# Shifted scores 24 steps behind the scores in place of 32, in an attention block on one core

## The chip, the cores and the metric

One core of one Trainium2 chip runs the whole program. The metric is device microseconds of one execution, the median over the runs. TensorE (PE) multiplies, VectorE (DVE) reduces, ScalarE (ACT) computes exponentials and copies results out of PSUM, GpSimd (POOL) splits numbers into a high and a low part, and SyncE (SP) starts nearly all DMAs.

## The reference

A transformer block with a conditioned LayerNorm over 8 batches of 512 positions, width 256, 16 heads of 16, MLP width 1024, float32. Cut to what matters:

```python
xn = modulate(layernorm(x), shift_a, scale_a)        # shift and scale from cond @ wt_attn
q, k, v = heads(xn @ wq + bq), heads(xn @ wk + bk), heads(xn @ wv + bv)
scores = einsum('bhqd,bhkd->bhqk', q, k) / sqrt(16)
out = einsum('bhqk,bhkd->bhqd', softmax(scores), v)
x = x + (out @ wo + bo)
x = x + gelu(modulate(layernorm(x), shift_f, scale_f) @ w1 + b1) @ w2 + b2
```

## The kernel before

Attention comes first for all 8 batches, then the MLP for all 8. Precision is kept by splitting every operand into a high and a low float32r part and multiplying the three larger products.

A **unit** is 4 heads of one batch, so a batch has 4 units and the kernel 32. For one unit the kernel does this:

1. SP copies the parts of q and k into `q_stack` and `k_stack` of the unit (`load_stacks`, 12 DMAs of 64 KB, line 296), so that one matmul of 48 rows gives the product of the split numbers.
2. PE computes 16 tiles of scores with queries on the partitions (`score_matmul`, L919), and DVE reduces each tile to the row's negated maximum (L740).
3. PE turns the maxima (`turn_max`, L887), ACT and DVE split them (`m_hi` L491, `m_lo` L636), and SP copies the two parts into two more rows of `q_stack` (`load_max`, L302, 2 DMAs).
4. PE computes 16 tiles again, now with keys on the partitions and with the maxima as two more rows, so the result is already score minus maximum. These are the **shifted scores** (`shifted_matmul`, L934). They alternate between two PSUM banks, and ACT takes each through the exponential into `probs` (L483).
5. PE sums values weighted by probabilities after every fourth tile (`sum_values`, L907, 4 matmuls into bank `pv`), four sums to a unit. ACT copies `pv` out (`take_pv`, L467), PE turns it (`turn_pv`, L896), and DVE divides by the row sums into `attn` (L643 and L647).

The order of all this is written out by hand. Each engine runs the same loops: over batches `i`, **steps** `g` (0 to 3, one for each unit `s = 4i + g` whose scores are made) and **slots** `t` (0 to 15, one tile each). In slot t of a step PE does score tile t of unit s and shifted tile t of unit s - 2, so the shifted scores are 32 slots behind. I write (g, t) for slot t of step g. At fixed slots the rest of the batch is done through one shared PSUM bank, `work`: the projections of q and k (`project_qk`), of v (`project_v`), the turned normalised input of the next batch (`turn_x`), the turned attention output of the batch before (`turn_attn`, L874) and its output projection (`project_out`, L834). ACT and DVE pick these up at the same slots.

Engines meet at semaphores, and each runs its own instructions strictly in the written order. PE's score tile n waits until DVE has reduced tile n - 3, its shifted tile n until ACT has taken tile n - 2. The first score of a step waits for the 12 copies of its unit (`stack_in`), the first shifted tile of a unit for its two rows of maxima (`max_in`). SP has one step's work at a time: in step s it issues `load_stacks` of unit s + 1, which waits until the shifted scores of unit s - 3 are done and POOL has split q and k, and then `load_max` of unit s - 1, which waits for `m_lo`.

The first batch (i = 0) is written out, the next six are a loop, and the last batch and the **drain** (i = 8: shifted scores of the last two units with no scores beside them) are written out again. In the first two steps there are scores only, and PE fills gaps with multiplications of no use (`keep_warm`, L848).

Of the kernel before, what the change touches and what calls it, by code (L numbers as in the profile page):

```python
# [16 lines left out]
def cond_transformer_block(nc, x, cond, ln1_w, ln1_b, ln2_w, ln2_b, wq, bq, wk, bk, wv, bv, wo, bo,  # L17
# [31 lines left out]
    LAG = 2  # L49
# [5 lines left out]
    TV = 8  # L55
# [3 lines left out]
    with ExitStack() as ctx:  # L59
# [134 lines left out]

        def steps(i):

            return UB if live(i, B) else UB - 1
# [54 lines left out]
        def _(sp):  # L252
# [173 lines left out]
        def _(act):  # L426
# [42 lines left out]
            def batch(i):  # L469
                for g in range(steps(i)):  # L470
                    s = UB * i + g
                    for t in range(TILES):
                        kt, _, _, h = prob_tile(t)
                        if live(s - LAG, UNITS):
                            u = s - LAG
                            wait(act, shifted_ok, TILES * u + t + 1)
                            if t % G == 0:
# [14 lines left out]
                        if t == 2 and live(s - 3, UNITS):  # L492
                            take_pv(s - 3)
# [6 lines left out]
                        if live(i + 1, B):  # L500
                            if (g, t) in ((1, 8), (1, 12)):
                                take_x(i + 1, int((g, t) == (1, 12)))
                            if (g, t) in ((2, 8), (2, 12)):
                                take_qk(i + 1, int((g, t) == (2, 12)))
                        if live(i - 1, B) and (g, t) in ((3, 0), (3, 8)):
                            take_attn(i - 1, int((g, t) == (3, 8)))
# [69 lines left out]
        def _(dve):  # L576
# [154 lines left out]
            def batch(i):  # L731
                for g in range(steps(i)):
                    s = UB * i + g
                    for t in range(TILES):
# [11 lines left out]
                        if t == 5 and live(s - 1, UNITS):  # L746
                            take_max(s - 1)
                        if t == TV + 1 and live(s - 3, UNITS):
                            take_pv(s - 3, (g + 1) % UB, i if g == 3 else i - 1)
# [15 lines left out]
                        if live(i - 1, B):  # L765
                            if (g, t) in ((3, 1), (3, 9)):
                                take_attn(i - 1, int((g, t) == (3, 9)))
                            if (g, t) in ((3, 5), (3, 13)):
                                take_x1(i - 1, int((g, t) == (3, 13)))
                        if live(i - 1, B) and (g, t) == (2, TILES - 1):  # L770
# [54 lines left out]
        def _(pe):  # L825
# [58 lines left out]
            def turn_max(u, slot):  # L884
                wait(pe, max_ok, TILES * (u + 1))
                wait(pe, attn_ok, u - 2)
                pe.transpose(turn[0:TILES, 0:P], neg_max[:, slot, :], ident[:, :]).then_inc(max_turned, 1)  # L887

            def turn_pv(u):
                wait(pe, pv_sb_ok, u + 1)  # L890
                if live(u + LAG, UNITS):
                    wait(pe, m_lo_ok, u + LAG + 1)
# [278 lines left out]
```

## Time and profile before

The time is 747.78 us, the median of 3 runs (746.67 to 751.06). The profiled execution took 746.4 us, of which the span of the core's instructions is 744.4 us.

| engine | busy, us | share of the span |
|---|---|---|
| PE, matmuls | 705.9 | 95% |
| DVE | 487.8 | 66% |
| ACT | 446.5 | 60% |
| POOL | 273.4 | 37% |

| stretch | from, us | to, us |
|---|---|---|
| set-up, weights, first projections | 0 | 36.1 |
| steps 0 and 1, scores only | 36.1 | 72.5 |
| scores and shifted scores together, 30 steps | 72.5 | 525 |
| drain | 525 | 547 |
| MLP | 547 | 744.4 |

Busy time of PE is modelled from pipelined matmuls, so 95% does not say that PE computes at its peak. It says that PE is seldom without an instruction to run. A wait of PE is read from the bracket at the end of a row, "[idle before <-releaser]". The granted clock is the share of full speed that PE was given: 1.00 is 2.4 GHz, 0.50 is 1.2 GHz.

### The profile page before, as it was taken

How to read it: one execution, taken by the hardware profiler on the slowest of the kernel's cores; microseconds unless marked ns; L12 is line 12 of the kernel's file. 1: busy time of each engine (PE TensorE's matmuls, PEld its weight loads, DVE VectorE, ACT ScalarE, POOL GpSimd, SP SyncE). 2: the span in 40 equal slices, each digit the busy share in tenths (PEclk: the TensorE clock that was granted, in tenths of full speed). 3: DMA queues.
4: the chain of work that ended last, by engine and by line, in shares of the span. 5: the costliest groups of instructions: out<-in, count | busy, mean ns of one | idle time of the engine just before them, and what ended most of it. 6: DMA issues, size and time to landing. Idle time of an engine off the chain costs nothing.

```text
span 744.4 us, 14203 instructions
## 1 busy us (share of the span) xinstructions
PE 705.9 (95%) x4320; PEld 439.9 (59%) x4320; DVE 487.8 (66%) x937; ACT 446.5 (60%) x830; POOL 273.4 (37%) x234
## 2 busy tenths in 40 slices
PE   7899989999999999999999999999999999999997
PEld 7866434445444454444544545434368999999996
DVE  4166587887888887788788788778423545355510
ACT  2211577766767775776777676677864444455442
POOL 2662206306215221520620612220043666556653
PEclk8665799999999998999999999999999999999999
DMA  9322331122212221122212221120000000000001
GB/s 308 99 54 64 123 78 46 45 65 61 48 43 57 61 55 43 43 58 63 51 43 54 61 58 43 47 69 17 2 2 1 29 29 0 28 28 28 28 1 57
DMA packets 25144, 38.95 MB, mean 52 GB/s; under 512 B 6646, under 2 KB 10012, under 8 KB 25116
## 3 DMA queue, kind: packets, MB, share of 16 engines
q1 hardware_dynamic: 22876, 32.82, 17.1%
q10 hardware_dynamic: 2240, 5.77, 2.0%
q8 instruction: 16, 0.26, 0.2%
q14 instruction: 12, 0.10, 0.0%
HBM read 8.67 MB, written 4.19 MB: 17 GB/s over the span
## 4 chain that ended last, share of the span: by engine, by line
PE 83%; DVE 7%; ACT 4%; issue 3%; SPq 1%; POOL 1%; DMA 1%; DVEq 0%; ACTq 0%
PE pv L907 15%; PE shifted L934 14%; PE work L834 14%; PE scores L834 12%; PE scores L919 7%; PE shifted L1098 6%; DVE neg_max L740 4%; PE pv L1098 3%; PE scores L1098 3%; ACT probs L483 3%; PE turn L896 2%; PE work L874 1%; PE turn L887 1%; SPq L296 1%; DVE at_lo L622 1%
## 5 line engine op out<-in xcount | busy, mean ns | idle before, releaser
L740 DVE TENSOR_REDUCE neg_max<-scores 128x1 f32<-128x512 f32 x512 | 329.7, 681 | 104.0 <-PE scores L919 102.8
L483 ACT ACTIVATE probs<-shifted 128x512 f32<-128x512 f32 x496 | 271.2, 598 | 92.9 <-PE shifted L934 89.4
L934 PE MATMUL shifted<-q_stack,k_stack 50*128 50x512 f32 x496 | 199.3, 467 | 16.4 <-ACT probs L483 15.4
L919 PE MATMUL scores<-k_stack,q_stack 48*128 48x512 f32 x512 | 195.6, 470 | 5.7 <-DVE neg_max L740 2.9
L934 PEld LDWEIGHTS shifted<-q_stack,k_stack 50*128 50x128 f32 x496 | 81.3, 188 | 155.5 <-ACT probs L483 133.2
L907 PE MATMUL pv<-probs,v_ones 128*32 128x512 f32 x1024 | 139.0, 615 | 1.5 <-ACT probs L483 1.5
L419 POOL TENSOR_TENSOR q_stack<-probs,q_stack 128x512 fp32r<-128x512 f32 x64 | 82.8, 1298 | 99.8 <-ACT probs L559 94.7
L556 ACT ACTIVATE q_stack<-scores,b_now 128x512 fp32r<-128x512 f32 x64 | 44.1, 690 | 87.0 <-PE scores L834 86.9
L919 PEld LDWEIGHTS scores<-k_stack,q_stack 48*128 48x128 f32 x512 | 80.0, 192 | 15.3 <-DVE neg_max L740 8.9
L328 POOL TENSOR_TENSOR rstd<-mean_var,eps 128x4 f32<-128x4 f32 x16 | 3.2, 201 | 167.5 <-DVE mean_var L586 167.5
L342 POOL TENSOR_TENSOR q_hi<-q_lo,zero 128x512 fp32r<-128x512 f32 x16 | 16.6, 1038 | 98.8 <-ACT q_lo L446 98.5
L595 DVE TENSOR_SCALAR xhat<-resid,mean_var,rstd 128x256 f32 (+1 forms) x36 | 36.6, 1078 | 24.3 <-POOL rstd L330 24.3
L1098 PE MATMUL shifted<-w_hi,q_stack 128*128 128x256 f32 x256 | 51.1, 283 | 0.1
L357 POOL TENSOR_TENSOR v_ones<-v_next,v_ones 128x256 f32<-128x256 f32 x32 | 20.5, 644 | 77.4 <-PE pv L907 75.7
L559 ACT ACTIVATE probs<-scores,b_now 128x512 f32<-128x512 f32 x64 | 43.6, 682 | 0.0
L1098 PEld LDWEIGHTS shifted<-w_hi,q_stack 128*128 128x128 f32 x256 | 42.0, 191 | 1.9 <-POOL q_stack L419 0.6
L834 PE MATMUL scores<-k_stack,w_hi 128*128 128x512 f32 x128 | 40.7, 399 | 1.6 <-DVE k_stack L793 1.6
L907 PEld LDWEIGHTS pv<-probs,v_ones 128*32 128x32 f32 x1024 | 20.3, 108 | 36.9 <-issue 29.3
L1098 PE MATMUL shifted<-w_lo,q_stack 128*128 128x256 f32 x128 | 36.2, 283 | 0.0
L446 ACT ACTIVATE q_lo<-work,qk_bias_now 128x512 f32<-128x512 f32 x16 | 11.0, 688 | 37.8 <-PE work L834 27.8
L1098 PE MATMUL pv<-w_hi,q_stack 128*128 128x256 f32 x128 | 28.2, 283 | 0.0
L1098 PE MATMUL scores<-w_hi,q_stack 128*128 128x256 f32 x128 | 28.1, 282 | 0.0
(171 smaller groups left out, 1199.7 us busy)
## 6 DMA issues: line engine op xcount, KB each, us to landing
q_stack<-q_hi SPq DMA_DIRECT2D x128, 64.0 KB, 2.3
k_stack<-k_hi SPq DMA_DIRECT2D x128, 64.0 KB, 2.2
q_stack<-q_lo SPq DMA_DIRECT2D x64, 64.0 KB, 2.3
k_stack<-k_lo SPq DMA_DIRECT2D x64, 64.0 KB, 2.2
out_dram<-resid ACTq DMA_DIRECT2D x8, 512.0 KB, 2.7
probs<-in_L_cond_w_dram SPq DMA_DIRECT2D x2, 1024.0 KB, 9.8
resid<-in_x_dram SPq DMA_DIRECT2D x1, 2048.0 KB, 8.0
resid<-in_x_dram SPq DMA_DIRECT2D x1, 1536.0 KB, 15.2
```

The source lines that it names most:

```text
L357: pool.tensor_tensor(rows[:, :, 0:HD], v, one_each, ALU.mult).then_inc(v_ok, 1)
L419: pool.tensor_tensor(h_lo[:, f % HB, :], h_full[:, f % HB, :], h_hi[:, f % HB, :].bitcast(F32), ALU.subtract).then_inc(h_lo_ok, 1)
L483: act.activation(probs[:, kt % 2, h, :], ring[t % len(ring)][:, :], ACT.Exp, scale=float(HD) ** -0.5).then_inc(exp_ok, 1)
L556: act.activation(h_hi[:, f % HB, :], scores[f % 2][:, :], ACT.Gelu, bias=b1_now[:, par, f:f + 1]).then_inc(h_hi_ok, 1)
L559: act.activation(h_full[:, f % HB, :], scores[f % 2][:, :], ACT.Gelu, bias=b1_now[:, par, f:f + 1]).then_inc(h_ok, 1)
L595: last = dve.tensor_scalar(xhat[:, t, :], resid[:, one(b), t, :].rearrange("p b d -> p (b d)"), mean_var[:, t, 0:1], rstd[:, t:t + 1], ALU ...
L740: dve.tensor_reduce(neg_max[:, g % 2, col:col + 1], scores[bank_of(TILES * g + t)][:, :], AX.X, ALU.max, negate=True).then_inc(max_ok, 1)
L834: last = pe.matmul(dst, left[a], right[b], start=(k == 0), stop=(k == n - 1))
L907: last = pe.matmul(pv[VW * h:VW * h + VW, :], v_ones[:, kt, VH * (G * unit + h):VH * (G * unit + h) + VW], probs[:, kt % 2, h, :], start=( ...
L919: pe.matmul(scores[bank_of(n)][:, :], q_stack[rows, g, pair, P * qt:P * qt + P], k_stack[rows, g, pair, :], start=True, stop=True).then_in ...
L934: pe.matmul(ring[t % len(ring)][:, :], k_stack[rows, slot, pair, P * kt:P * kt + P], q_stack[rows, slot, pair, :], start=True, stop=True). ...
L1098: last = pe.matmul(acc, (h_hi, h_lo)[a][:, f % HB, P * t:P * t + P], (w2_hi, w2_lo)[b][:, f, :], start=(f == 0 and n == 0 and t % 2 == 0), ...
```

## The change

Shifted tile t - 8 of unit s - 1 is now made in slots 8 to 15, and tile t + 8 of unit s - 2 in slots 0 to 7 (`late`). So a unit's shifted scores begin in slot 8 of the next step and are 24 slots behind. Everything that depends on them is moved:

- The four sums of a unit move from slots 6, 10, 14 and 2 to 14, 2, 6 and 10.
- ACT's copy of `pv` moves from slot 2 to 10, `turn_pv` from 8 to 14, and DVE's division from 9 to 15 (`TV`), one step earlier than before.
- DVE takes `m_lo` at slot 3 in place of 5.
- SP issues `load_max` before `load_stacks` in each step.
- `turn_attn` and `project_out` of the batch before begin at (2, 0) in place of (3, 0), and the second half of the output projection is at (3, 4) in place of (3, 12). `project_qk` of the next batch moves from (2, 8) and (2, 12) to (2, 12) and (3, 0).
- The 8 matmuls of `keep_warm` in slots 12 to 15 of step 1 are gone.
- The drain has two steps in place of three.

```diff
-    LAG = 2
+    LEAD = T * G // 2
-    TV = 8
+    TV = 14
+        def late(t):
+
+            return (1, t - LEAD) if t >= LEAD else (2, t + TILES - LEAD)
...
-            return UB if live(i, B) else UB - 1
+            return UB if live(i, B) else 2
...
+                    if live(u - 2, UNITS):
+                        load_max(u - 2, (g - 1) % UB)
                     if live(u, UNITS):
                         load_stacks(u, slot, i if g + 1 < UB else i + 1, m)
-                    if live(u - 2, UNITS):
-                        load_max(u - 2, (g - 1) % UB)
...
-                        if t == 2 and live(s - 3, UNITS):
-                            take_pv(s - 3)
+                        if t == 10 and live(s - 2, UNITS):
+                            take_pv(s - 2)
...
-                        if t == 5 and live(s - 1, UNITS):
+                        if t == 3 and live(s - 1, UNITS):
                             take_max(s - 1)
...
-                            if g == 1 and t >= 12:
-                                keep_warm(2)
...
-                        if t in (6, 10, 14) and live(s - LAG, UNITS):
-                            sum_values(s - LAG, (g + LAG) % UB, (t - 6) // G, i if g >= LAG else i - 1)
-                        if t == TV and live(s - 3, UNITS):
-                            turn_pv(s - 3)
+                        if t == 14 and live(s - 1, UNITS):
+                            sum_values(s - 1, (g - 1) % UB, 0, i if g >= 1 else i - 1)
+                        if t in (2, 6, 10) and live(s - 2, UNITS):
+                            sum_values(s - 2, (g - 2) % UB, (t + 2) // G, i if g >= 2 else i - 1)
+                        if t == TV and live(s - 2, UNITS):
+                            turn_pv(s - 2)
...
-                    if (g, t) == (2, 8):
+                    if (g, t) == (2, 12):
                         wait(pe, xm_lo_ok, 2 * i + 4)
+                        wait(pe, at_lo_ok, 2 * i)
                         project_qk(i + 1, 0)
-                    if (g, t) == (2, 12):
+                    if (g, t) == (3, 0):
                         wait(pe, qk_ok, 4 * i + 5)
                         project_qk(i + 1, 1)
                 if live(i - 1, B):
-                    if (g, t) == (3, 0):
+                    if (g, t) == (2, 0):
...
-                    if (g, t) == (3, 12):
+                    if (g, t) == (3, 4):
                         wait(pe, at_lo_ok, 2 * i)
+                        wait(pe, qk_ok, 4 * i + 6 if live(i + 1, B) else 0)
                         project_out(i - 1, 1)
```

SP, first step of the loop over batches, before. The first five rows are the 12 copies of the next unit's stack, the last two the rows of maxima.

```order
L296 DMA q_stack<-q_hi 16x2x512 x4
L296 DMA q_stack<-q_lo 16x2x512 x2
L296 DMA k_stack<-k_hi 16x2x512 x2
L296 DMA k_stack<-k_lo 16x2x512 x2
L296 DMA k_stack<-k_hi 16x2x512 x2
L302 DMA q_stack<-m_hi 2x8x128
L302 DMA q_stack<-m_lo 2x8x128
```

The same step on SP in the changed kernel.

```order
L306 DMA q_stack<-m_hi 2x8x128
L306 DMA q_stack<-m_lo 2x8x128
L290 ISA
L300 DMA q_stack<-q_hi 16x2x512 x4
L300 DMA q_stack<-q_lo 16x2x512 x2
L300 DMA k_stack<-k_hi 16x2x512 x2
L300 DMA k_stack<-k_lo 16x2x512 x2
L300 DMA k_stack<-k_hi 16x2x512 x2
```

All 12 copies of the stack now stand behind the two copies that wait for `m_lo`.

PE before, last batch, from the sum at slot 14 of step 1 to the turned maxima at slot 2 of step 2. L907 is a sum, L934 a shifted tile, L919 a score tile, L887 the turned maxima.

```order
L907 MATMUL pv<-probs,v_ones 32x512 x4
L934 MATMUL shifted<-q_stack,k_stack 128x512
L919 MATMUL scores<-k_stack,q_stack 128x512 x2
L934 MATMUL shifted<-q_stack,k_stack 128x512 x2
L919 MATMUL scores<-k_stack,q_stack 128x512 x2
L934 MATMUL shifted<-q_stack,k_stack 128x512
L887 MATMUL turn<-ident,neg_max 16x128
```

PE in the changed kernel, the same place. L901 is `turn_pv`, L879 `turn_attn`.

```order
L912 MATMUL pv<-probs,v_ones 32x512 x4
L901 MATMUL turn<-ident,pv_sb 128x128 x4
L943 MATMUL shifted<-q_stack,k_stack 128x512
L924 MATMUL scores<-k_stack,q_stack 128x512 x2
L943 MATMUL shifted<-q_stack,k_stack 128x512
L879 MATMUL work<-ident,attn 128x128 x4
L943 MATMUL shifted<-q_stack,k_stack 128x512
L924 MATMUL scores<-k_stack,q_stack 128x512 x2
L943 MATMUL shifted<-q_stack,k_stack 128x512
L892 MATMUL turn<-ident,neg_max 16x128
```

`turn_attn` now stands two slots behind the `turn_pv` whose result DVE must first divide into `attn`, and the turned maxima four slots behind it.

## Rows read from the trace of the kernel before

**Rows 1.** Windows: stretch, its length, busy time by engine, PEclk, DMA share, GB/s.

```profile
65.00:84.50 19.50, 19.26 (x60) 10.88 (x60) 10.25 (x18) 6.54 (x13) 0.05 (x1) 0.50 0.33 98
...
165.00:225.00 60.00, 57.10 (x365) 28.12 (x364) 49.44 (x96) 42.91 (x84) 19.13 (x17) 1.00 0.22 53
```

**Rows 2.** Timeline of PE, the turned maxima, slot 2 of a step: start, duration, instruction.

```profile
91.65 0.28 PE L887 MATMUL turn<-ident,neg_max 128*16 128x128 f32 x1
104.58 0.28 PE L887 MATMUL turn<-ident,neg_max 128*16 128x128 f32 x1
...
225.26 0.28 PE L887 MATMUL turn<-ident,neg_max 128*16 128x128 f32 x1
...
240.94 0.28 PE L887 MATMUL turn<-ident,neg_max 128*16 128x128 f32 x1
...
255.18 0.28 PE L887 MATMUL turn<-ident,neg_max 128*16 128x128 f32 x1
...
269.93 0.28 PE L887 MATMUL turn<-ident,neg_max 128*16 128x128 f32 x1
...
285.59 0.28 PE L887 MATMUL turn<-ident,neg_max 128*16 128x128 f32 x1
...
348.27 0.28 PE L887 MATMUL turn<-ident,neg_max 128*16 128x128 f32 x1
...
468.92 0.28 PE L887 MATMUL turn<-ident,neg_max 128*16 128x128 f32 x1
...
484.53 0.28 PE L887 MATMUL turn<-ident,neg_max 128*16 128x128 f32 x1
...
497.97 0.28 PE L887 MATMUL turn<-ident,neg_max 128*16 128x128 f32 x1
...
510.65 0.28 PE L887 MATMUL turn<-ident,neg_max 128*16 128x128 f32 x1
...
525.63 0.28 PE L887 MATMUL turn<-ident,neg_max 128*16 128x128 f32 x1
```

**Rows 3.** Timeline of SP's queue in step 2 of a batch, first and last issues.

```profile
253.61 2.52 SPq L296 DMA_DIRECT2D q_stack<-q_hi  x4
...
259.97 1.23 SPq L296 DMA_DIRECT2D k_stack<-k_hi  x2
261.24 0.55 SPq L302 DMA_DIRECT2D q_stack<-m_hi  x1
```

**Rows 4.** DMA issues: count, KB each, median us from issue to landing.

```profile
k_stack<-k_hi SPq DMA_DIRECT2D x128, 64.0 KB, 2.2
```

**Rows 5.** Timeline of DVE in step 0 of a batch.

```profile
227.04 0.69 DVE L740 TENSOR_REDUCE neg_max<-scores 128x1 f32<-128x512 f32 x1 [0.73 <-PE scores L919]
...
229.50 0.27 DVE L636 TENSOR_TENSOR m_lo<-turn,m_hi 16x128 fp32r<-16x128 f32 x1
...
233.88 0.42 DVE L647 TENSOR_TENSOR attn<-turn,recip 128x256 f32<-128x256 f32 x1
```

**Rows 6.** Timeline of PE in step 0, slots 5 to 10.

```profile
227.82 0.50 PE L934 MATMUL shifted<-q_stack,k_stack 50*128 50x512 f32 x1 [0.61 <-ACT probs L483]
...
230.07 0.40 PE L934 MATMUL shifted<-q_stack,k_stack 50*128 50x512 f32 x1
...
231.89 0.60 PE L896 MATMUL turn<-ident,pv_sb 128*128 128x128 f32 x4
232.42 0.50 PE L934 MATMUL shifted<-q_stack,k_stack 50*128 50x512 f32 x1
...
233.09 1.06 PE L907 MATMUL pv<-probs,v_ones 128*32 128x512 f32 x8
```

**Rows 7.** Timeline of PE in the first batch, steps 1 and 2.

```profile
67.57 1.22 PE L848 MATMUL turn<-ident 128*128 128x128 f32 x4
...
77.71 1.93 PE L907 MATMUL pv<-probs,v_ones 128*32 128x512 f32 x8
```

**Rows 8.** Timeline of PE in the drain, the last sum.

```profile
544.70 1.07 PE L907 MATMUL pv<-probs,v_ones 128*32 128x512 f32 x8 [0.69 <-ACT probs L483]
```

More of the change, by code:

```diff
@@ L472, in batch @@
                     for t in range(TILES):
[L473 to L477, printed above, removed]
+                        d, tt = late(t)
+                        kt, _, _, h = prob_tile(tt)
+                        if live(s - d, UNITS):
+                            u = s - d
+                            wait(act, shifted_ok, TILES * u + tt + 1)
+                            if tt % G == 0:
                                 wait(act, pv_ok, T * u + kt - 1)
@@ L502, in batch @@
                                 take_x(i + 1, int((g, t) == (1, 12)))
[L503 to L506, printed above, removed]
+                            if (g, t) in ((2, 12), (3, 0)):
+                                take_qk(i + 1, int((g, t) == (3, 0)))
+                        if live(i - 1, B) and (g, t) in ((2, 0), (2, 8)):
+                            take_attn(i - 1, int((g, t) == (2, 8)))
                         if not live(i, B) and (g, t) in ((0, 12), (1, 4)):
@@ L765, in batch @@
                         if live(i - 1, B):
[L766 to L770, printed above, removed]
+                            if (g, t) in ((2, 1), (2, 9)):
+                                take_attn(i - 1, int((g, t) == (2, 9)))
+                            if (g, t) in ((2, 5), (3, 5)):
+                                take_x1(i - 1, int((g, t) == (3, 5)))
+                        if live(i - 1, B) and (g, t) == (1, TILES - 1):
                             value_bias_columns(i - 1)
@@ L885, in turn_max @@
                 wait(pe, max_ok, TILES * (u + 1))
-                wait(pe, attn_ok, u - 2)
+                wait(pe, attn_ok, u - 1)
                 pe.transpose(turn[0:TILES, 0:P], neg_max[:, slot, :], ident[:, :]).then_inc(max_turned, 1)
@@ L890, in turn_pv @@
                 wait(pe, pv_sb_ok, u + 1)
-                if live(u + LAG, UNITS):
-                    wait(pe, m_lo_ok, u + LAG + 1)
+                if live(u + 1, UNITS):
+                    wait(pe, m_lo_ok, u + 2)
                 else:
@@ L922, in shifted_matmul @@
             def shifted_matmul(i, g, t, u):
-                slot = (g + LAG) % UB
-                if t == 0:
+                d, tt = late(t)
+                slot = (g - d) % UB
+                if tt == 0:
                     wait(pe, max_in[slot % 2], 32 * (u // 2 + 1) if isinstance(u, int)
-                         else 64 * i + 32 * (g // 2))
+                         else 64 * i + 32 * ((g + 1) // 2))
                 ring = shifted_ring(i)
-                if t == 0 and not live(i, B):
+                last = isinstance(i, int) and i == B and g == 0
+                if last and t == len(shifted):
                     wait(pe, max_ok, TILES * UNITS)
-                first = isinstance(i, int) and i == B and g == 0 and t < len(ring)
-                wait(pe, exp_ok, TILES * u - (t == 0) if first else TILES * u + t + 1 - len(ring))
-                kt, e, pair, _ = prob_tile(t)
+                if last and t < len(ring):
+                    wait(pe, exp_ok, TILES * u + tt + 1 - len(shifted))
+                else:
+                    wait(pe, exp_ok, TILES * u + tt + 1 - len(ring))
+                kt, e, pair, _ = prob_tile(tt)
                 rows = slice(HALF * e, HALF * e + K_B)
@@ L943, in batch @@
                                 score_matmul(i, g, t, s)
-                            if not score and live(s - LAG, UNITS):
-                                shifted_matmul(i, g, t, s - LAG)
+                            if not score and live(s - late(t)[0], UNITS):
+                                shifted_matmul(i, g, t, s - late(t)[0])
                         if isinstance(i, int) and i == 0:
@@ L986, in project @@
                         wait(pe, qk_ok, 4 * i + 2)
+                        wait(pe, x1_ok, 2 * i - 2)
                         project_qk(i, 2)
```

14 lines of the change are left out of this document (6 added, 8 removed).

## The prediction, made before the changed kernel was run

> **What bounds the kernel now.** I read the busy shares by stretch first, then the turned maxima of all steps as a clock for the steps, then SP's queue and the chains around them.
>
> In a whole batch of attention PE is busy 57.1 of 60.0 us, DVE 49.4 and ACT 42.9, at full clock [rows 1]. So PE's stream of instructions is the bound, and it waits for about 2.9 us a batch. The turned maxima stand in slot 2 of every step; I call their start the mark of a step. The marks of one batch are 15.68, 14.24, 14.75 and 15.66 us apart, 60.33 in all [rows 2]. The steps differ because projections of 1.5 us each lie in them: one takes from 230.07 to 231.89, of which 0.3 is the shifted tile [rows 6].
>
> SP's queue is idle for half of a step, and nothing waits for it. Its 12 stack copies go out one after the other from 253.61 to 261.20, 7.6 us at 0.6 us each, and a copy lands 2.2 us after its issue [rows 3, 4]. Before, they start as soon as the step starts, so they have landed some 3 us before the next step. This slack is what the change spends.
>
> **The change part by part.** All terms are against the profiled execution, 746.4 us (span 744.4 and 2.0 around it). The median of the runs, 747.8, is 1.4 above it.
>
> *SP's chain.* The copies of the stack are now behind the maxima's two copies, which wait for `m_lo`. From the mark of a step: DVE ends the reduction of slot 3 at 227.73, 2.5 us after the mark 225.26, and `m_lo` takes 0.27 [rows 2, 5], so 2.7. The two small copies take 0.55 each and a gap, 1.2 [rows 3]. The 12 take 7.6, the last starts 0.6 before their end and lands 2.2 later [rows 3, 4]. Sum: 2.7 + 1.2 + 7.6 - 0.6 + 2.2 = 13.1 us after the mark. Until then PE can't start slot 0 of the next step, and from there to the next mark it needs slot 0 (0.5) and slots 1 and 2 (0.67, the distance 232.42 to 233.09) [rows 6], 1.2 with rounding. So no step from mark to mark can be shorter than 14.3, plus what stands at its slot 0. Behind the waiting score on PE are that slot's shifted tile and all that follows, so ACT and DVE run dry too.
>
> *Attention output.* `turn_attn` at (2, 0) needs the `attn` that DVE makes from `turn_pv` at (1, 14). From `turn_pv` at 231.89 to the end of `attn` at 234.30 is 2.4 us, while PE is through `turn_pv` and two slots in 1.2 (231.89 to 233.09) [rows 5, 6]. So PE waits 1.2 us there once a batch. Before, seven slots lay between. The same wait before the turned maxima at slot 2 is covered in steps 1 to 3 by what stands at slot 0, and in step 0 by SP's wait.
>
> *Maxima for slot 8.* The second small copy starts 3.3 us after the mark. If it takes the 2.2 of a large one, it lands at 5.5. PE came to slot 8 at 4.8 in step 0, of which 0.61 was a wait behind ACT's copy of `pv` that now moves to slot 10 [rows 6]. In steps 1 to 3 a projection in slot 4 covers it. No row shows a small copy's landing: between 0 (it lands in 0.9) and 0.7 net of the wait that goes. I take 0.3.
>
> Now step by step, mark to mark:
> - Step 0 to 1: same projections, 15.68 + 0.3. The stack (13.1) is in as PE arrives (15.68 - 1.2 - 1.5 = 13.0).
> - Step 1 to 2: gains `turn_attn` (0.6) and its wait (1.2). Unabsorbed that is 16.0, wholly absorbed 14.8, which is also what SP's chain allows (13.1 + 0.5 + 0.6 + 0.7 = 14.9). I take 15.2: +1.0.
> - Step 2 to 3: has one projection more. PE alone: 14.75 + 1.5 less some 0.6 of waits that it covers, 15.6. SP's chain: 14.3 + 1.5 for the k projection at slot 0, and 0.2 because `at_lo` delays slot 3 on DVE, 16.0: +1.3.
> - Step 3 to 0: loses a projection and a turn. PE alone 15.66 - 2.1 = 13.6, but SP's chain holds it at 14.3: -1.4, with 0.7 of waiting.
>
> That is +1.2 us a batch. The loop has six: +7.2. In the first batch the last step is 12.93 long [rows 2] and becomes 14.3: +1.4. In the last batch the steps of 15.61, 13.44, 12.68 and 14.98 [rows 2] become 15.9, 15.0, 14.5 and 13.4 (no stack is loaded in the fourth): +2.1.
>
> *Drain.* From the mark at 525.63 to the last sum at 544.70 lie 8 distances from sum to sum, 2.4 us each [rows 2, 8]. Seven sums are left of nine, and before the last of them there is only one tile. The work between two sums (exponentials on ACT, sums on PE) stays as it is. -5.0, between -4 and -6.
>
> *Prologue.* In steps 1 and 2 the clock is 0.50 [rows 1]. The `keep_warm` matmuls go, four slots of 1.15 us (-4.6) [rows 7]. Eight shifted tiles beside scores (+1.3, at about 0.16 each more than the scores alone), two sums at 1.93 (+3.8) and one `turn_pv` (+0.5) come in before the mark of step 3 [rows 7]. The half clock ends at 84.5, and the work before that was the q projection; this is now four slots later, but there is no PE work of no use, so I hold the end of the half clock where it is. Net +1.0. Bounds: -6 if the clock doesn't fall (19.5 us at half clock, of which DVE's 10.3 and ACT's rings leave perhaps 6), and +4 if it stays low for another step's quarter.
>
> *At nothing:* the second half of the output projection at (3, 4) waits for nothing that isn't 8 slots old; POOL's splits of k end 5 us into step 3, before SP reaches the k copies; the 2 MB load of x is issued some 5 us later in the first batch and is needed 15 us after that.
>
> Sum: 1.0 + 1.4 + 7.2 + 2.1 - 5.0 = +6.7, so 753.1 against 746.4, and **754.5 us** as a median.
>
> The Trainium skill, "DMA: Bandwidth & Descriptors", "Issuing engines are not separate DMA queues", says that the time to initiate a DMA is usually small relative to the DMA itself. Read so, twelve copies would land little later than one, and the SP terms would vanish. Here the issue is 0.6 us against 2.2 to landing, times twelve, so the rows speak against it.
>
> **Rivals.**
> 1. *The chain is hidden, and the eight slots are won.* PE's waits for ACT and DVE, 2.9 us a batch [rows 1], are taken up by the new waits one for one, or the stack lands before slot 0. Then only the drain counts: 746.4 - 5.0 = 741.4, as a median about 743. For it: every new wait lets ACT and DVE catch up, and the ring waits vanish. Against: the shortest step has 0.7 us that nothing fills. It decides at a wait for the stack below 0.3 us at slot 0. The skill's sentence above would lead here.
> 2. *Half absorbed.* The waits exist but cost 0.5 us a batch over all: 746.4 + 1.0 + 3.5 - 5.0 = 745.9, a median of about 747.5, no change.
> 3. *The clock.* One fall cost a batch 348.27 - 285.59 = 62.68 against 60.33, so 2.3 us [rows 2]. It came at a place like the others. If waits of 0.7 to 1.2 us at three places bring one in every batch, 754.5 + 7 x 2.3 = 771. The skill, "TensorE: Matmul & The Clock Gate", "A second HAM failure mode: psum-queue depth-cycling", tells of PE idling briefly between groups until its clock swings. Here PE waits in every batch, and the clock stayed full in most, as in the one of rows 1.
> 4. *The shift isn't reached:* the shifted tile at slot 8 waits for its maxima in every step, 0.7 us each and not absorbed. Then 28 steps add up to 0.4 each over my sum, 765.
>
> **Chances.** The forecast 0.52, rival 1 0.15, rival 2 0.20, rivals 3 and 4 together 0.13. A measurement of this kernel tells about 0.5% (3.7 us) from no change. Faster than 744.0: rival 1, and a little of a clock that stays high, 0.16. Between: rival 2 and the low end of the forecast, 0.22. Slower than 751.5: 0.62. The forecast's own range is 750 to 760. The range to hold 8 in 10 takes in rival 2 and touches 1 and 4: 743 to 765.
>
> **What would show it.** In the profile of the changed kernel the marks of a batch should be about 16.0, 15.2, 16.0 and 14.3 us apart. PE (L924, scores) should wait for a DMA into the stacks at slot 0 of step 0 in every batch, 0.7 us, and L879 for DVE's `attn` by 1.2. SP's queue should be issuing from the third microsecond after a mark to the twelfth. From the mark of step 32 to the MLP there should be 5 us less. I am wrong if the last of the 12 copies is issued well before 11 us after the mark, if the batch stays at or under 60.3 us while the waits are there (then PE's other waits gave way), or if the half clock of the prologue is gone.

## The result, and the profile of the changed kernel

The changed kernel takes 782.15 us, the median of 4 runs (779.9 to 786.95), where the kernel before takes 747.22 beside it on the same chip (4 runs, 745.95 to 751.06). The ratio is 1.0467, with a 95% interval from 1.0404 to 1.053. That is 27.6 us over the predicted 754.5 and 17 us above the top of the range. The direction was right, the size was not.

The page of the changed kernel: the span, the busy time of PE, the granted clock of TensorE in 40 slices, and the shares of the chain that ended last, by engine.

```profile
span 780.8 us, 14193 instructions
...
PE 730.4 (94%) x4304; PEld 443.9 (57%) x4304; DVE 491.1 (63%) x937; ACT 448.2 (57%) x830; POOL 272.9 (35%) x234
...
PEclk8756979998998998999999799999899999999999
...
PE 73%; SPq 14%; DMA 6%; ACT 3%; issue 2%; DVE 2%; POOL 1%; DVEq 0%; ACTq 0%
```

PE's busy time grew from 705.9 to 730.4 us although it has fewer instructions, so part of the loss is matmuls that ran slower. SP's queue and the DMAs are a fifth of the chain.

Step for step, as turned maxima (L892, the mark of a step). The first two rows are step 3 of one batch, the last five a whole batch at full clock, to be held against [rows 2].

```profile
225.22 0.28 PE L892 MATMUL turn<-ident,neg_max 128*16 128x128 f32 x1
...
240.42 0.28 PE L892 MATMUL turn<-ident,neg_max 128*16 128x128 f32 x1
...
372.09 0.28 PE L892 MATMUL turn<-ident,neg_max 128*16 128x128 f32 x1
...
388.45 0.28 PE L892 MATMUL turn<-ident,neg_max 128*16 128x128 f32 x1
...
403.74 0.28 PE L892 MATMUL turn<-ident,neg_max 128*16 128x128 f32 x1
...
419.99 0.28 PE L892 MATMUL turn<-ident,neg_max 128*16 128x128 f32 x1
...
435.19 0.29 PE L892 MATMUL turn<-ident,neg_max 128*16 128x128 f32 x1
```

This batch takes 435.19 - 372.09 = 63.10 us. The steps are 16.36, 15.29, 16.25 and 15.20 long, where they were 15.68, 14.24, 14.75 and 15.66.

What stands between the two marks 225.22 and 240.42 is SP's chain. First SP's queue in that step, all of it:

```profile
227.89 0.55 SPq L306 DMA_DIRECT2D q_stack<-m_hi  x1
228.48 0.54 SPq L306 DMA_DIRECT2D q_stack<-m_lo  x1
229.23 2.52 SPq L300 DMA_DIRECT2D q_stack<-q_hi  x4
231.79 1.23 SPq L300 DMA_DIRECT2D q_stack<-q_lo  x2
233.06 1.22 SPq L300 DMA_DIRECT2D k_stack<-k_hi  x2
234.33 1.23 SPq L300 DMA_DIRECT2D k_stack<-k_lo  x2
235.60 1.23 SPq L300 DMA_DIRECT2D k_stack<-k_hi  x2
```

Then PE at its end, slots 0 to 2 of step 0:

```profile
238.58 0.49 PE L924 MATMUL scores<-k_stack,q_stack 48*128 48x512 f32 x1 [0.61 <-DMA k_stack<-k_hi]
238.72 0.61 PE L943 MATMUL shifted<-q_stack,k_stack 50*128 50x512 f32 x2
239.06 0.52 PE L924 MATMUL scores<-k_stack,q_stack 48*128 48x512 f32 x2
239.99 0.50 PE L943 MATMUL shifted<-q_stack,k_stack 50*128 50x512 f32 x1 [0.41 <-ACT probs L488]
240.42 0.28 PE L892 MATMUL turn<-ident,neg_max 128*16 128x128 f32 x1
240.62 1.85 PE L912 MATMUL pv<-probs,v_ones 128*32 128x512 f32 x8
```

The maxima's copies start 2.67 us after the mark and the score starts at 13.36. From there to the next mark it takes 1.84, as the shifted tile waits once more for ACT, which had run dry. The last row shows the second loss: these eight sum matmuls take 1.85 us, where eight take 1.06 at full clock [rows 6].

The windows of the changed kernel say the same. They are the stretch of rows 1 and the 6.5 us behind this wait; the columns are those of [rows 1].

```profile
165.00:225.00 60.00, 56.03 (x327) 26.45 (x323) 46.02 (x88) 39.54 (x77) 16.71 (x15) 0.94 0.22 53
240.50:247.00 6.50, 6.24 (x25) 1.64 (x24) 4.89 (x11) 3.01 (x6) 0.00 (x0) 0.52 0.05 11
```

A granted clock of 0.52 is the lower level of 1.2 GHz for nearly the whole stretch. Such a stretch, a **fall**, begins at the start of step 0 in five of the loop's six batches. Steps 0 to 1 are then 19.80, 18.32, 18.37, 19.85 and 19.82 long, in place of 16.36: 14.4 us. Before, it happened once, for 2.35 us (18.03 against 15.68).

The 36.4 us of the spans (780.8 - 744.4), by marks:

| part | before, us | after, us | difference | predicted |
|---|---|---|---|---|
| start to the mark of step 3 | 91.65 | 91.97 | +0.3 | +1.0 |
| step 3 of the first batch | 12.93 | 15.53 | +2.6 | +1.4 |
| six loop batches | 364.34 | 393.94 | +29.6 | +7.2 |
| last batch | 56.71 | 64.53 | +7.8 | +2.1 |
| drain and MLP | 218.77 | 214.83 | -3.9 | -5.0 |

The 29.6 are 16.6 of longer steps at full clock (6 x 2.77), 12.0 more of half clock (14.4 - 2.35), and 1.0 left over: the first loop batch has 1.3 more than the others at full clock, and the last step of the sixth 0.3 less.

### The profile page after: what moved, and what is told of

The parts are those of the page before. It is cut to its first block, busy times and chain, and to the rows that moved or that the text cites. A ratio compares the mean times of both kernels' runs of the same rounds, so it can differ in the third digit from the quotient of the medians.

```text
span 780.8 us, 14193 instructions
## 1 busy us (share of the span) xinstructions
PE 730.4 (94%) x4304; PEld 443.9 (57%) x4304; DVE 491.1 (63%) x937; ACT 448.2 (57%) x830; POOL 272.9 (35%) x234
## 4 chain that ended last, share of the span: by engine, by line
PE 73%; SPq 14%; DMA 6%; ACT 3%; issue 2%; DVE 2%; POOL 1%; DVEq 0%; ACTq 0%
SPq L300 13%; PE work L839 13%; PE shifted L943 13%; PE pv L912 12%; PE scores L839 11%; PE scores L924 6%; PE shifted L1108 6%; DMA k_stack<-k_hi 5%; PE pv L1108 3%; PE scores L1108 3%; ACT probs L488 2%; PE turn L901 1%; PE work L858 1%; DVE neg_max L745 1%; PE pv L983 1%
## 5 line engine op out<-in xcount | busy, mean ns | idle before, releaser
L488 ACT ACTIVATE probs<-shifted 128x512 f32<-128x512 f32 x500 | 277.5, 602 | 131.9 <-PE shifted L943 127.5
L943 PE MATMUL shifted<-q_stack,k_stack 50*128 50x512 f32 x500 | 211.7, 484 | 16.9 <-ACT probs L488 16.2
L924 PE MATMUL scores<-k_stack,q_stack 48*128 48x512 f32 x512 | 204.2, 483 | 20.0 <-DMA k_stack<-k_hi 14.0
L943 PEld LDWEIGHTS shifted<-q_stack,k_stack 50*128 50x128 f32 x500 | 85.2, 194 | 153.7 <-ACT probs L488 105.9
L912 PE MATMUL pv<-probs,v_ones 128*32 128x512 f32 x1024 | 147.3, 649 | 1.5 <-ACT probs L488 1.5
L924 PEld LDWEIGHTS scores<-k_stack,q_stack 48*128 48x128 f32 x512 | 82.9, 197 | 32.9 <-DVE neg_max L745 16.0
L346 POOL TENSOR_TENSOR q_hi<-q_lo,zero 128x512 fp32r<-128x512 f32 x16 | 16.6, 1039 | 171.1 <-ACT q_lo L450 171.1
L901 PEld LDWEIGHTS turn<-ident,pv_sb 128*128 128x128 f32 x128 | 13.4, 140 | 27.6 <-issue 26.0
```

What stands on the lines that cost most here:

```text
L488: act.activation(probs[:, kt % 2, h, :], ring[t % len(ring)][:, :], ACT.Exp, scale=float(HD) ** -0.5).then_inc(exp_ok, 1)
L912: last = pe.matmul(pv[VW * h:VW * h + VW, :], v_ones[:, kt, VH * (G * unit + h):VH * (G * unit + h) + VW], probs[:, kt % 2, h, :], start=( ...
L924: pe.matmul(scores[bank_of(n)][:, :], q_stack[rows, g, pair, P * qt:P * qt + P], k_stack[rows, g, pair, :], start=True, stop=True).then_in ...
L943: pe.matmul(ring[t % len(ring)][:, :], k_stack[rows, slot, pair, P * kt:P * kt + P], q_stack[rows, slot, pair, :], start=True, stop=True). ...
```

## The experiments

Each is compared with the kernel before that ran beside it on the same chip, and its interval is one of 95%. Batches and waits are read from one profiled execution each. A **stop** is a wait of PE with no shifted tile running beside it. Line numbers of kernels with a longer SP part are a few higher. "Slot 13 or 14" is where PE turns the summed values (`TV`).

**The order on SP.** The changed kernel with SP's old order, all copies of the stack before the maxima:

```diff
-                    if live(u - 2, UNITS):
-                        load_max(u - 2, (g - 1) % UB)
                     if live(u, UNITS):
                         load_stacks(u, slot, i if g + 1 < UB else i + 1, m)
+                    if live(u - 2, UNITS):
+                        load_max(u - 2, (g - 1) % UB)
```

> The changed kernel with the old order on SP: all 12 stack copies, then the maxima, in every step. Theory 1: no wait for the stack at slot 0 of steps 1 to 3, but in step 3 of a batch the maxima stand behind k copies that wait for POOL until about 3.5 us after the mark, so they land near 13 us after the mark where slot 8 wants them at 5.5: PE waits some 7 us there once a batch. Time 775 to 800. Rival (SP's order is of no weight): 782 as the changed kernel, with no wait for the maxima over 1 us.

Measured: 817.88 us (2 runs), ratio 1.095 (1.0851 to 1.1049). The waits of PE over its whole span (total, times, longest):

```profile
PE shifted L943 <- DMA q_stack<-m_lo: 26.1, 14, 3.7
PE shifted L943 <- ACT probs L488: 13.8, 39, 0.5
PE work L879 <- DVE attn L652: 9.0, 7, 1.3
```

With a lag of 24 slots the maxima can't wait behind 12 copies: shifted tile 0 waits 26.1 us for them in all. The longest wait is 3.7 us, where some 7 were expected, and the time is above the expected 775 to 800 all the same. The mean granted clock is 0.889, against 0.936 in the changed kernel, so much of the loss is half clock. The new order on SP is needed for the shorter lag; its price is the later stack. The third row is a wait that the changed kernel hides: with the stack early, `turn_attn` waits 1.3 for `attn` in every batch.

**The kernel before with the new order on SP** (the same lines swapped the other way):

> The kernel before with one part of the change alone: SP issues the maxima ahead of the stack in each step. DVE makes m_lo at slot 5 there, some 4.3 us after the mark. Theory 1: stack in at 4.3 + 1.2 + 0.2 + 7.6 - 0.6 + 2.3 = 15.0 us after the mark, so a step is at least 16.3, and 17.8 and 17.0 with the v projection and the attention output at slot 0: about 67 us a batch against 60.3, time 790 to 805. Rival (the shorter distance of the shifted scores makes the loss, not SP's order): 747 as before.

Measured: 845.92 us (2 runs), ratio 1.1326 (1.1259 to 1.1392), well above what was expected. `m_lo` stands at slot 5 there, and SP's chain starts 5.0 to 5.8 us after the mark in the loop, for some 4.3 in the expectation and 2.67 in the changed kernel at full clock. Its waits over the span:

```profile
PE scores L919 <- DMA k_stack<-k_hi: 47.7, 20, 5.0
PE shifted L934 <- ACT probs L483: 7.5, 23, 0.5
```

With 47.7 us of waits the loss was 99 us, so more than half of it is not waiting. The mean granted clock was 0.864 over its span of 844.6 us, against 0.958 before: worked out from these, some 230 us at half clock against 62. Here the idle time of PE came with a loss larger than itself.

**Splitting SP's order.** Stack copies first, but in step 3 only those of q, then the maxima, then those of k. The last argument of `load_stacks`, new here, says which stacks it loads, 0 for q and 1 for k:

```diff
+                    if live(u, UNITS):
+                        load_stacks(u, slot, i if g + 1 < UB else i + 1, m, (0,) if g == 3 else (0, 1))
                     if live(u - 2, UNITS):
                         load_max(u - 2, (g - 1) % UB)
-                    if live(u, UNITS):
-                        load_stacks(u, slot, i if g + 1 < UB else i + 1, m)
+                    if g == 3 and live(u, UNITS):
+                        load_stacks(u, slot, i + 1, m, (1,))
```

> The changed kernel, with one thing else: SP issues the next unit's stack before the maxima, as soon as its slot is free, and in step 3 only the six q copies before the maxima and the six k copies behind them. Theory 1 (SP's chain of maxima, then 12 copies, then landing makes the loss): the wait for a DMA at slot 0 goes in all steps, the marks of a batch stand about 15.9, 15.2, 15.6 and 13.6 us apart, the clock falls that follow the wait go with it, and the time is 742 to 750. Rival (the new places of the sums, the attention output and the projections on PE make the loss, and SP's wait only shows it): the batch stays over 63 us and the time over 770.

Measured: 770.13 us (764.92 to 773.23), ratio 1.0304 (1.0249 to 1.0358). The waits for the stack are gone from the loop, but a batch at full clock still takes 63.08 us. Both numbers are those of the rival in the expectation, not of the theory. PE at (2, 0):

```profile
334.08 0.63 PE L882 MATMUL work<-ident,attn 128*128 128x128 f32 x4 [1.29 <-DVE attn L655]
```

The step waits 1.29 for `attn` now, and the maxima come 0.76 late at (1, 8). The batch is as long as before the split. What it won is less half clock, some 77 us in place of 100 over the span (from mean granted clocks of 0.950 and 0.936): the stretches of 6.5 to 10.5 us at the start of step 0 are gone (one of 10.5 came elsewhere, behind maxima 1.45 late at (1, 8) of the first loop batch), and shorter ones of 3 to 3.5 us came, four behind this new stop and one behind the late maxima at (1, 8). In the same kernel, one batch earlier, PE from the turned maxima of step 2 on, behind a wait of the same 1.29:

```profile
270.72 0.28 PE L895 MATMUL turn<-ident,neg_max 128*16 128x128 f32 x1
270.93 1.77 PE L915 MATMUL pv<-probs,v_ones 128*32 128x512 f32 x8
...
273.78 0.58 PE L842 MATMUL work<-wo_hi,at_hi 128*128 128x256 f32 x1
274.16 0.41 PE L842 MATMUL work<-wo_lo,at_hi 128*128 128x256 f32 x1
274.37 0.37 PE L842 MATMUL work<-wo_hi,at_lo 128*128 128x256 f32 x1
274.58 0.28 PE L842 MATMUL work<-wo_hi,at_hi 128*128 128x256 f32 x1
```

The eight sums run at half clock. The projection that starts 3 us after the mark starts at half clock too, and within 1 us its matmuls are back at 0.28. At the start of step 0 the first projection comes 5.5 us after the mark or later.

**Filling the idle time.** The changed kernel with four 128x128 matmuls of no use into `work`, ahead of the waiting score at (0, 0), from the second batch on:

```diff
                     for t in range(TILES):
+                        if g == 0 and t == 0 and live(i - 1, B) and live(i, B):
+                            wait(pe, x1_ok, 2 * i - 2)
+                            for _ in range(4):
+                                pe.matmul(work[:, 128:256], ident[:, :], ident[:, :], start=True, stop=True)
```

> The changed kernel with four multiplications of no use (128x128, into the bank work) at slot 0 of step 0 in every batch from the second, ahead of the score that waits for its stack. Theory 2 (the clock falls in the changed kernel because PE stands idle at that wait): the falls at this place go, five of them at 2 to 3.5 us each, and the time drops by about 12 us to 770, with the same lengths of steps otherwise. Rival (what stands around slot 0, matmuls of 48 and 50 rows with few others, is enough for the fall, whether PE idles or not): the falls stay and the time is 782 to 785.

Measured: 769.09 us (764.65 to 775.13), ratio 1.0302 (1.0234 to 1.037). The full-clock batch takes 63.4 us, no less than without the fill, and the stretches at half clock behind (0, 0) are gone from the loop after its first batch. So about 13 us of the 35 lost are clock, and filling PE's idle time at this one place takes them back. At the start of the first loop batch PE still stood idle for 0.56 us behind the fill, and there the clock fell. Two short stretches of 3.5 us came behind (2, 0). The four matmuls take away idle time and add work at once; no run here tells the two apart.

**`m_lo` a slot earlier.** DVE takes it at slot 2:

```diff
-                        if t == 3 and live(s - 1, UNITS):
+                        if t == 2 and live(s - 1, UNITS):
                             take_max(s - 1)
```

> The changed kernel with one number changed: DVE takes m_lo at slot 2 in place of 3, so ahead of a reduction that waits for PE's sum. m_lo should be done about 1.2 to 1.4 us after the mark in place of 2.65, and all that hangs on it comes 1.3 us earlier: stack in at 12.0, maxima for slot 8 at 4.2. Theory 1 (the chain from m_lo costs both the waits and, through them, the clock): no wait for a DMA at slot 0 or slot 8, the falls of the clock at step 0 go, the wait for the attention output stays at 1.3 us a batch, a batch is 61.5 to 62 us, time 755 to 764. Rival (the fall comes from what lies around slot 0, with or without a wait): the falls stay and the time is 775 or more.

Measured: 759.85 us (752.08 to 762.73), ratio 1.0142 (1.0071 to 1.0212). The wait for the stack at (0, 0) is gone but for one, 0.81 us at the end of the first batch, with 10.5 us at half clock behind it. PE at (2, 0):

```profile
386.32 0.63 PE L879 MATMUL work<-ident,attn 128*128 128x128 f32 x4 [0.92 <-DVE attn L652]
```

**The values turned a slot earlier** (`TV = 13` in place of 14, so `attn` is ready a slot earlier):

> The changed kernel with the pv turn at slot 13 in place of 14, and DVE's division at 14 in place of 15, so that the sum of slot 14 (1.0 us) stands between the turn and what waits for attn. Theory: the wait for attn (1.3 us where the stack is not late) goes, but the waits for the stack at slot 0 stay and take its place in part, and the falls stay: 774 to 782. Rival (the attention output is what starts the falls): under 770.

Measured: 783.33 us (776.77 to 784.59), ratio 1.0476 (1.0423 to 1.053), no better than the changed kernel. PE at (2, 0):

```profile
330.66 0.49 PE L924 MATMUL scores<-k_stack,q_stack 48*128 48x512 f32 x1 [0.83 <-DVE neg_max L745]
```

The releaser named is a reduction, but the score at slot 0 waits for several things. SP's last two copies are issued from 327.69 to 328.92, so by the 2.2 us of [rows 4] the last lands near 330.5: it is the stack. One batch later the clock fell behind this stop, and stayed low across the whole projection that starts at 398.74:

```profile
395.80:402.50 6.70, 6.70 (x28) 3.76 (x28) 3.20 (x8) 2.29 (x6) 0.00 (x0) 0.50 0.05 12
```

**Both:**

> Both of these edits: m_lo at slot 2 and the pv turn at slot 13. If the loss of the changed kernel is made of these two chains and the clock falls that follow their waits, nothing of it is left: a batch of 60.2 to 60.8 us, no falls after 100 us, and the drain's 5 us are won: 740 to 748, at or under the kernel before. If the new places of the projections cost something by themselves, a batch stays over 61.5 and the time over 752.

Measured: 744.17 us (12 runs, 739.86 to 751.77), ratio 0.9962 (0.9926 to 0.9999). A shift of two small pieces by one slot takes back all 35 us. That it is faster than the kernel before is barely shown, as the interval ends at 0.9999. The waits of PE in one batch, 361 to 421 us:

```profile
PE shifted L943 <- ACT probs L488: 1.8, 4, 0.5
```

Nothing but the ring waits is left in such a batch. (The stack was late twice all the same, for 0.99 us at the end of the first batch and 0.67 at the end of the first loop batch, and the clock stayed full.) The page shows the clock, 9 tenths or more from the fifth slice on.

```profile
span 739.4 us, 14193 instructions
...
PEclk9765999999999999999999999999999999999999
```

**The kernel before without `keep_warm`** in slots 12 to 15 of step 1 (the lines that the change takes out, and nothing else):

> The kernel before with one part of the change alone: the 8 multiplications of no use in slots 12 to 15 of step 1 are left out. They take 4.6 us at half clock. If they only take time: 743 (mark of step 2 at 70.5 in place of 74.7, limited by DVE). If they hold the clock up for what follows: the low clock lasts longer and the time is 747 or more.

Measured: 743.64 us (10 runs, 738.46 to 751.54), ratio 0.9929 (0.9893 to 0.9964). This one part brings as much as the repaired whole.

**Place and length of the wait.** Three kernels from "both", each with one `m_lo` moved back:

```diff
-                        if t == 2 and live(s - 1, UNITS):
+                        if t == (3 if g == 3 else 2) and live(s - 1, UNITS):
```

In the second it reads `3 if g == 1`, in the third `4 if g == 3`. The first:

> The kernel with m_lo in slot 2 and the transposed values at slot 13 (744.2 us), but in step 3 alone m_lo is again in slot 3. The last stack copy then lands at about 13.3 us after the mark of step 3, where PE needs it at 12.8, and two ring waits follow: the step grows from 14.15 to about 15.1. If only the wait counts: 7 x 1.0, so 750 to 752. Theory (a short wait of PE at the start of step 0 makes the clock fall): half-clock stretches of 3 to 10 us behind the first slots of step 0 in most batches, 2 to 3.5 us each, so 758 to 768. Rival (the falls of the changed kernel came from the sum of all its waits, or from the place of the waits in step 2): no falls in step 0, 750 to 752.

Measured: 761.75 us (756.1 to 763.94), ratio 1.0195 (1.015 to 1.024). PE at (0, 0) to (0, 2) of one batch, and the window behind:

```profile
422.26 0.49 PE L924 MATMUL scores<-k_stack,q_stack 48*128 48x512 f32 x1 [0.83 <-DVE neg_max L745]
...
424.34 0.38 PE L892 MATMUL turn<-ident,neg_max 128*16 128x128 f32 x1
424.65 1.94 PE L912 MATMUL pv<-probs,v_ones 128*32 128x512 f32 x8
```

```profile
424.00:430.00 6.00, 5.74 (x22) 1.78 (x25) 4.01 (x10) 3.11 (x7) 0.00 (x0) 0.50 0.15 36
...
358.00:364.00 6.00, 4.77 (x30) 1.59 (x28) 4.62 (x10) 3.29 (x7) 0.00 (x0) 1.00 0.18 42
```

The second window lies around the same wait (0.82 us, at 360.98) one batch earlier, and there the clock stayed. In the profiled execution it fell behind (0, 0) three times in seven. The first two of these stops were longer, 1.84 and 2.34 us, as the stack came later there; of the five of 0.75 to 0.83 one brought a fall.

The second, with the late `m_lo` in step 1:

> The same with the late m_lo in step 1 alone, so the same wait of PE for the stack stands at the start of step 2, ahead of the turned attention. The step grows from 14.15 to about 15.1: 7 x 1.0, so 750 to 752 if only the wait counts. Theory (the place matters: behind the start of step 2 the clock didn't fall in the changed kernel, though PE waited there too): no half-clock stretches in step 2, 750 to 752. Rival (any such wait brings a fall): half-clock stretches in step 2 in most batches, 758 to 768.

Measured: 752.62 us (751.0 to 755.24), ratio 1.0099 (1.0065 to 1.0133). PE at (2, 0), and the window behind:

```profile
323.38 0.49 PE L924 MATMUL scores<-k_stack,q_stack 48*128 48x512 f32 x1 [0.82 <-DVE neg_max L745]
```

```profile
325.00:331.00 6.00, 6.00 (x44) 2.79 (x42) 5.22 (x10) 3.84 (x10) 0.00 (x0) 1.00 0.10 25
```

The wait is the same, and no stretch at half clock begins behind it in any batch. The same late `m_lo` is 9 us dearer at the start of step 0 than at the start of step 2. Two falls still came, at the start of step 0 in the first two loop batches, and PE had stopped for the stack there too, for 1.00 and 0.57 us:

```profile
103.15 0.49 PE L924 MATMUL scores<-k_stack,q_stack 48*128 48x512 f32 x1 [1.00 <-DMA k_stack<-k_hi]
```

The third, with `m_lo` in slot 4 in step 3:

> As the first of these three, with m_lo in slot 4 in step 3: the wait at the start of step 0 is longer by 0.7 us. Only the wait: 7 x 1.7, so 755 to 757. Theory (the wait at that place starts the falls): 766 to 778, with longer or more half-clock stretches than with slot 3. Rival: no falls, 755 to 757.

Measured: 768.84 us (766.12 to 774.44), ratio 1.0325 (1.0269 to 1.0381). The wait at (0, 0) is up to 1.3 us, a full-clock batch takes 61.87 (61.30 with slot 3), and three stretches at half clock of 3 to 13.5 us begin in the loop behind that stop.

The last is the first of these three with the four matmuls of no use ahead of the waiting score:

> The kernel with the late m_lo in step 3 alone (761.8 us), and four 128x128 matmuls of no use ahead of the waiting score at the start of step 0, from the second batch on. They lie inside the wait, so the steps stay as long as they are at full clock (15.2 for step 3). Theory (it is the idle of PE at that place that brings the falls): the half-clock stretches behind the start of step 0 are gone from the loop, 750 to 754, near the 752.6 us of the late m_lo in step 1. Rival (the falls come from the chain's lateness or from what lies in step 0): 758 to 764, half-clock stretches as without them.

Measured: 752.75 us (747.6 to 754.14), ratio 1.0084 (1.0054 to 1.0113). PE at (0, 0), where the four matmuls have eight records, and the window behind it:

```profile
286.04 1.16 PE L953 MATMUL work<-ident 128*128 128x128 f32 x8
287.13 0.50 PE L924 MATMUL scores<-k_stack,q_stack 48*128 48x512 f32 x1
...
288.43 0.49 PE L943 MATMUL shifted<-q_stack,k_stack 50*128 50x512 f32 x1 [0.34 <-ACT probs L488]
288.85 0.28 PE L892 MATMUL turn<-ident,neg_max 128*16 128x128 f32 x1
```

```profile
289.00:295.00 6.00, 5.55 (x34) 2.55 (x34) 5.64 (x18) 3.95 (x8) 0.00 (x0) 1.00 0.19 46
```

The score starts no earlier (a full-clock batch is 61.31 with the fill and 61.30 without), yet the time falls by 9.0 us, and no stretch at half clock is left in the loop. That was read from the fastest of the five runs (747.60, mean granted clock 0.971); the others have 0.961 to 0.964, so they had more half clock at places that no kept trace shows.

The full-clock batch of each kernel, from marks as above:

| kernel | 0 to 1 | 1 to 2 | 2 to 3 | 3 to 0 | batch | median, us |
|---|---|---|---|---|---|---|
| before | 15.68 | 14.24 | 14.76 | 15.65 | 60.33 | 747.2 |
| predicted | 16.0 | 15.2 | 16.0 | 14.3 | 61.5 | 754.5 |
| changed | 16.36 | 15.29 | 16.25 | 15.20 | 63.10 | 782.2 |
| split order | 16.66 | 16.36 | 15.71 | 14.35 | 63.08 | 770.1 |
| `m_lo` at slot 2 | 16.20 | 15.27 | 15.71 | 14.35 | 61.53 | 759.9 |
| `TV` = 13 | 16.55 | 15.14 | 16.24 | 15.19 | 63.12 | 783.3 |
| both | 16.00 | 14.14 | 15.88 | 14.16 | 60.18 | 744.2 |
| both, late in step 3 | 16.03 | 14.14 | 15.94 | 15.19 | 61.30 | 761.8 |
| both, late in step 1 | 15.98 | 15.14 | 15.87 | 14.16 | 61.15 | 752.6 |
| late in step 3, filled | 15.98 | 14.12 | 15.92 | 15.29 | 61.31 | 752.8 |

The column "1 to 2" shows two waits side by side. Each of the two edits alone leaves the step at 15.1 to 15.3, and both together bring it to 14.14. That the turned values came a slot earlier was worth nothing alone, and 15.7 us on top of the other edit (759.9 to 744.2).

## Why the prediction missed

*The two chains*, SP's and the one through `attn`, were named as they are. Most predicted signs came: the waits of PE at slot 0, SP busy from the third microsecond after a mark to the twelfth, the drain shorter. The wait of L879 for `attn` by 1.2 us in every batch did not: it stands once, with 0.4 us, since the stack came later. What failed is the price of a stop, in two terms, the restart of the shifted tiles and the clock. Undoing the lateness of the chain and of `attn` gave all of the loss back.

*SP's chain* was predicted to end 13.1 us after the mark and ends at 13.36 [rows 3, 4]. The 0.26 are a gap of 0.21 between the small copies and the large ones, and rounding.

*"PE needs slot 0 (0.5) and slots 1 and 2 (0.67)"* failed. That distance was read where the ring of shifted tiles was full [rows 6]. After a stall it takes 1.84, because ACT had run dry and the ring has to fill again. With the 0.26 above, that makes step 3 to 0 15.20 and not 14.3, the largest miss at full clock: 0.9 a batch, of which 0.64 are the restart. "PE alone" was too short as well for this step: 13.6 in the sum, and 14.16 in the kernel with both edits, where it waits for no stack.

*Step 0 to 1* was 16.0 and came out at 16.36, though 16.00 in the kernel with both edits. Shifted tile 0 starts 5.11 after the mark (377.20 - 372.09) and 4.65 there, 0.46 for which I took 0.3. *Step 1 to 2* was right at 15.2 for 15.29, but for the other of the two reasons: the sum gave the wait to `attn`, and the stack, which I had as a lower bound there (14.9), came later. *Step 2 to 3* was 16.0 for 16.25. Together with step 3 to 0 a full-clock batch is 1.6 us above the prediction, 9.6 in the loop.

*The clock was kept out of the sum.* This is the larger miss in the loop, 12.0 us more at half clock. I had it as a rival with one fall of 2.3 us in a batch, and gave it and another rival 0.13 together. The argument was that PE waits in every batch before and the clock stayed full. But those waits are 0.2 to 0.6 us at a ring, and the new one at (0, 0) is a stop in which the shifted tiles stand still too. Falls came in five of six batches, at 2.0 to 3.5 each. The rival was right in kind, and at 771 short mainly by the longer steps. The fill runs show it as a cause: with the stack as late and the steps as long, the time is 761.75 without the fill and 752.75 with it. In the kernel before, PE waits 0.34 and 0.28 us at the same slots of step 0 (346.47 and 347.84), and its one fall in the loop came there (285.89).

The Trainium skill, "TensorE: Matmul & The Clock Gate", "A second HAM failure mode: psum-queue depth-cycling", tells of a kernel in which TensorE pauses briefly and often between groups of matmuls, and its clock swings. Read for this kernel it leads to the rival's time and not to the forecast's, and the changed kernel's rows and the fill runs side with it: 0.52 granted behind waits of 0.61 and 0.41 us in a stretch that was busy otherwise.

*The first batch's step 3* cost 2.6 for 1.4: its chain ends 13.7 after the mark (105.64 - 91.97), and the restart comes on top. *The last batch* cost 7.8 for 2.1. Its last step is 16.80 for a predicted 13.4, of which some 2.5 lie in a stretch at half clock (548 to 555 us), behind a stop of 1.83 us for the stack. The kernel with both edits needs 14.14 there, so 0.7 of the rest is my sum. The step before is 16.30 for 14.5. In it two copies took 2.27 us to issue, where a pair takes 1.23 elsewhere, and the chain ended 14.4 after its mark. That was chance, and not rare: the kernel with `TV` = 13 has a pair of 2.15 in the same step (533.69), and that step is 16.17 long.

*The prologue* was +1.0 and came out at +0.3. One execution can't judge either number. "Both" and "late in step 3" run the same work up to this mark and have it at 88.67 and 92.02, with some 41 and 55 us at half clock before it. The median of the kernel before without `keep_warm` (743.64 against 748.39) shows that these matmuls cost more than they gave; what the new work in those steps costs stays open. *The drain* was -5.0 and is -3.9 with the MLP; -4.2 in the kernel with both edits.

What the shorter lag is worth by itself can be read from the kernel with both edits, against before: -3.0 up to the mark of step 3, +1.5 in step 3, -1.8 in the loop (a fall of 2.35 is absent), +2.5 in the last batch, -4.2 behind it, -5.0 in all. What the drain wins, the first and the last batch give back. The 3.0 lie inside the spread of 3.35 just named, and whether they come from `keep_warm` is not shown. The two kernels, at 744.17 and 743.64 with wide spreads of single runs, can't be told apart.

*What stays open.* Why a stop brings a fall in some batches and not in others. In the changed kernel stops of 0.61 us at (0, 0) brought one (238.58) and brought none (370.24). Over the unfilled kernels with the new lag, and where the clock was full before the stop, I count 32 stops of 0.5 us or more at (0, 0), with 17 falls, and at (2, 0), the fill run taken in, 50 with 11. The falls at (2, 0) are ten of 3 to 3.5 us, in four kernels (stacks first, split order, fill, `m_lo` at slot 2), and one of 6.8 us, with `TV` = 13. In the changed kernel and in the one with the late `m_lo` in step 1 there are none. The ten end near the start of a projection and the one lasts across it, so a projection doesn't always end a fall. Whether a projection moved to the start of step 0 would shorten the long ones was not tried.

## What to carry over

Before moving work behind another engine's result, write down for each consumer how late every one of its inputs would be, not only the latest. Here two were late at the same slot, and removing either left that step as long as it was. Price a new stop of the bounding engine as three things: the wait, the refill of the rings behind it, and the clock; the third may be larger than the first. To see whether it is, put work of no use into the stop. If the time falls while the steps stay as long, it was the clock.

## What the hardware did that was not expected

- A wait of PE of 0.61 to 1.61 us for the stack and one of 0.4 behind it, at the start of step 0 in a stretch that is 93% busy (56.03 of 60), is followed by 6.5 to 10.5 us at 1.2 GHz in five of six batches. With four small matmuls of no use in the first of these waits the clock stays at 2.4 GHz there in all loop batches but the first.
- `m_lo` a slot late costs 8 us in all (744.2 to 752.6) in front of step 2 and 9 us more in front of step 0 (761.8).
- A run of 99 us of loss (845.92) had 47.7 us of waits for the stack. The rest came with some 230 us at half clock, against 62 before.
- A pair of 64 KB copies takes SP 1.23 us to issue, and now and then up to 2.3: 2.27 at 540.71 in the changed kernel, 2.15 at 533.69 with `TV` = 13, 2.18 at 157.70 with both edits. Each kept trace has one to five such slow copies behind its first steps. Where SP's chain has no slack, one of them is a stop of PE: the last of the three is why the stack was late at the end of the first loop batch.
